# A two-layer graph kernel: the rows are dealt to the quadrants in lots of 1280, and the second layer's pieces become 640 columns wide

## The edit

Each quadrant of 32 partitions now owns one lot of 1280 rows and columns of the graph, where before it owned 512 of each half of the first 4096 and 256 of the last 1024. The order of rows in PSUM, in `res`, in the output and in the second layer's `f` follows from that. In the first layer the flipped panel is read through a view with one more level (`j t c` where it was `t c`); the number and size of its matmuls stay. In the second layer:

- a group is 4 pieces of 5120 elements for each partition (8 row blocks x 640 columns) where it was 5 of 4096; there are 7 places where there were 9; each piece is 20 column blocks of matmuls that write 256 columns each;
- each quadrant's share of a piece is 2 DMAs with rows of 2560 bytes, where it was mostly 1 DMA with rows of 2048 bytes, or of 1024 bytes in the fifth piece;
- 3 pieces are turned before `f` is there, where 4 were;
- in the last group the first 256 rows are finished first (a bank of their own for the others), each of the last two pieces is loaded and turned in two halves of 320 columns, and the output is made and stored for 256 rows at a time.

```diff
-    HT = 16
-    MAIN = 2 * HT
+    MAIN = 32
     REST = TILES - MAIN
     ALL = PANELS * CHUNKS
 
-
     GW = 512
     GROUPS = N // GW
-    HALVES = 5
-    UNITS = GROUPS * HALVES
-    SLOT = 2 * CHUNK
-    SLOTS = 9
+    PW = 640
+    PIECES = 4
+    UNITS = GROUPS * PIECES
+    BLOCKS = PW // BLK
+    SLOT = 8 * PW
+    SLOTS = 7
...
-        def flipped_main(i):
+        def flipped(i):
             at = i * CHUNKS % RING * CHUNK
-            return big[:, at:at + 4 * CHUNK].rearrange("p (a t c) -> p a t c", a=2, t=HT)
-
-        def flipped_rest(i):
-            at = (i * CHUNKS % RING + 4) * CHUNK
-            return big[:, at:at + CHUNK].rearrange("p (t c) -> p t c", t=REST)
+            return big[:, at:at + CHUNKS * CHUNK].rearrange("p (j t c) -> p j t c", j=4, t=10)
 
         def piece(n):
             at = n % SLOTS * SLOT
-            return big[:, at:at + SLOT].rearrange("p (b c) -> p b c", b=8 if n % HALVES < 4 else 16)
+            return big[:, at:at + SLOT].rearrange("p (b c) -> p b c", b=8)
 
...
+        LOT = N // 4
+
+        out_lots = out.rearrange("(j m) e -> j m e", j=4)
+        out_main = out_lots[:, 0:1024].rearrange("j (a s r k) e -> a r j k s e", a=2, s=4, r=G)
+        out_rest = out_lots[:, 1024:LOT].rearrange("j (s r k) e -> r j k s e", s=2, r=G)
+        adj_lots = adj.rearrange("(j m) c -> j m c", j=4)
+        adj_main = adj_lots[:, 0:1024].rearrange("j (a s r k) c -> a r j k s c", a=2, s=4, r=G)
+        adj_rest = adj_lots[:, 1024:LOT].rearrange("j (s r k) c -> r s k j c", s=2, r=G)
+
+        def sums(R, half):
+
+            return H[3] if R == GROUPS - 1 and half else H[R % 2]
 
...
-            s, r = divmod(c, G)
-            return 8 * r + 4 * v + s if v < 2 else MAIN + 2 * r + s
-
-        def strips(g, n):
-
-            R, j = n // HALVES, n % HALVES
-            place = piece(n)[BLK * g:BLK * g + BLK, :, :]
-            c, w = (j // 2 * SPLIT // 2 + g * 512, 512) if j < 4 else (SPLIT + g * 256, 256)
+            t, r = divmod(BLOCKS * v + c, G)
+            return 8 * r + t if t < 8 else MAIN + 2 * r + t - 8
+
+        def place_of(n):
+
+            R, j = divmod(n, PIECES)
+            return (R, j // 2, j % 2) if R < GROUPS - 1 else (R, j % 2, j // 2)
+
+        def parts(n):
+
+            return 2 if n >= UNITS - 2 else 1
+
+        def strips(g, n, part):
+
+            R, v, half = place_of(n)
+            w = PW // parts(n)
+            c = g * LOT + v * PW + part * w
+            place = piece(n)[BLK * g:BLK * g + BLK, :, part * w:part * w + w]
             if R < 8:
-                rows_of = adj[0:SPLIT].rearrange("(a m r k) c -> a r k m c", a=2, m=16, r=G)[R // 4, R % 4]
-                m = slice(j % 2 * 8, j % 2 * 8 + 8) if j < 4 else slice(0, 16)
-                return [(place, rows_of[:, m, c:c + w])]
-            rows_of = adj[SPLIT:N].rearrange("(m r k) c -> r k m c", m=8, r=G)
-            if j < 4:
-                return [(place, rows_of[2 * (R - 8) + j % 2][:, :, c:c + w])]
-            return [(place[:, 8 * r:8 * r + 8, :], rows_of[2 * (R - 8) + r][:, :, c:c + w]) for r in range(2)]
-
-        def loaded(n):
-
-            return sum(4 * 16 * (2 if m % HALVES == 4 and m // HALVES >= 8 else 1)
-                       for m in range(n % SLOTS, n + 1, SLOTS))
+                return [(place[:, 4 * j:4 * j + 4, :], adj_main[R // 4, R % 4, 2 * half + j][:, :, c:c + w])
+                        for j in range(2)]
+            return [(place[:, s:8:2, :], adj_rest[2 * (R - 8) + half, s][:, :, c:c + w]) for s in range(2)]
+
+        def there(n, part):
+            return last_full[n - UNITS + 2] if part else unit_full[n % SLOTS]
+
+        def loaded(n, part):
+
+            return (1 if part else n // SLOTS + 1) * 4 * 2 * 16
 
         def panels_before(n):
 
-            return PANELS - 3 + (2 * n + 1) // CHUNKS
-
-        SP_ALONE = (7, 8)
-        FIRST = 4
+            return PANELS - 3 + (((n + 1) * SLOT - 1) // CHUNK) // CHUNKS
+
+        SP_ALONE = (6,)
+        FIRST = 3
 
...
+                for part in range(parts(n)):
+                    for g in range(4 if n in SP_ALONE else 2):
+                        for dst, src in strips(g, n, part):
+                            sp.dma_start(dst, src).then_inc(there(n, part), 16)
+            for r in range(2):
+                sp.wait_ge(obuf_ready, GROUPS + r)
+                for j in range(2):
+                    dst, src = last_rows(r, j)
+                    sp.dma_start(dst, src).then_inc(stored_last, 16)
...
-                pe.wait_ge(flipped, (i + 1) * CHUNKS)
-                main, rest = flipped_main(i), flipped_rest(i)
+                pe.wait_ge(chunk_flipped, (i + 1) * CHUNKS)
+                panel = flipped(i)
 
                 def to_main(b, r, a):
                     p = slice(BLK * r, BLK * r + BLK)
-                    return pe.matmul(H[r][HALF * a:HALF * a + HALF, :], t_sb[p, i % 2, b, :], main[p, a, :, b * BLK:(b + 1) * BLK],
+                    return pe.matmul(H[r][HALF * a:HALF * a + HALF, :], t_sb[p, i % 2, b, :], panel[p, :, 4 * a:4 * a + 4, b * BLK:(b + 1) * BLK],
...
-                                     rest[p, :, b * BLK:(b + 1) * BLK], start=(i == 0 and b < 2 and r % 2 == 0),
+                                     panel[p, :, 8:10, b * BLK:(b + 1) * BLK], start=(i == 0 and b < 2 and r % 2 == 0),
...
+            def last_out(r):
+
+                R = GROUPS - 1
+                pe.wait_ge(fT_ready, R + 1)
+                pe.wait_ge(nT_ready, R + 1 + r)
+                if r == 0:
+                    pe.wait_ge(o1_ready, R)
+                    pe.wait_ge(o2_ready, R)
+                to = (TR, LATE)[r]
+                pe.matmul(to[:, 0:P], fT[:, R % 2, r, :], w1T[:, :], start=True, stop=True)
+                for s in range(2):
+                    n = 2 * r + s
+                    mm = pe.matmul(to[:, (4 + s) * E:(4 + s + 1) * E], nT[:, R % 2, n * P:(n + 1) * P], w2T[:, :],
+                                   start=True, stop=True)
+                mm.then_inc(out_psum, 1)
+
+            turned = 0
+            for n in range(UNITS):
+                R, v, half = place_of(n)
+                j = n % PIECES
+                if j == 0 and R >= 2:
                     pe.wait_ge(nT_ready, R - 1)
-                for j in range(HALVES):
-                    v, n = j // 2, R * HALVES + j
-                    if R == 0 and j % 2 == 0:
-                        pe.wait_ge(f_ready, G * v + G if v < 2 else 2 * G + 1)
-                    pe.wait_ge(unit_t_full, n + 1)
-                    blocks = 16 if j < 4 else 8
-                    rows_in = slice(j % 2 * 256, j % 2 * 256 + 256) if j < 4 else slice(0, GW)
-                    for c in range(blocks):
-                        if n == UNITS - 1 and c == blocks // 2:
-                            pe.wait_ge(unit_t_full, n + 2)
-                        a = HALF * (c % 2)
-                        mm = pe.matmul(H[R % 2][a:a + HALF, rows_in], f_sb[:, column_tile(v, c), :],
-                                       piece(n)[:, :, c * BLK:(c + 1) * BLK], start=(j == 0 and c < 2),
-                                       stop=(j == HALVES - 1 and c >= blocks - 2), skip_group_check=True)
-                    mm.then_inc(unit_used, 1)
-                    if j == 1:
-                        group_out_t(R)
-                        if R:
-                            group_out(R - 1)
-            group_out(GROUPS - 1)
+                if n == 0:
+                    pe.wait_ge(f_ready, G)
+                if n == 2:
+                    pe.wait_ge(f_ready, 2 * G + 1)
+                lead = j == 0 or R == GROUPS - 1 and j == 2
+                for c in range(BLOCKS):
+                    if c % (BLOCKS // parts(n)) == 0:
+                        turned += 1
+                        pe.wait_ge(unit_t_full, turned)
+                    if n == 0 and c == 4 * G:
+                        pe.wait_ge(f_ready, 2 * G)
+                    a = HALF * (c % 2)
+                    mm = pe.matmul(sums(R, half)[a:a + HALF, 256 * half:256 * half + 256],
+                                   f_sb[:, column_tile(v, c), :], piece(n)[:, :, c * BLK:(c + 1) * BLK],
+                                   start=(lead and c < 2), stop=(v == 1 and c >= BLOCKS - 2), skip_group_check=True)
+                mm.then_inc(unit_used, 1)
+                if j == 1:
+                    group_out_t(R)
+                    if R:
+                        group_out(R - 1)
+                if n == UNITS - 2:
+                    last_out(0)
+            last_out(1)
 
...
-                until = min(UNITS, R * HALVES + max(8, 13 - R))
+                until = min(UNITS, R * PIECES + max(6, 10 - R))
...
-                act.wait_ge(unit_used, (R + 1) * HALVES)
+                act.wait_ge(unit_used, (R + 1) * PIECES - (2 if R == GROUPS - 1 else 0))
...
+                        if R == GROUPS - 1 and r == 1:
+                            act.wait_ge(unit_used, UNITS)
```

(89 more changed lines are left out.)

## The program it belongs to

```python
N, E = 5120, 64
h = relu(layernorm(x))                       # x is [N, 64]
e = p * ((diag[:, None] * h) @ W) + h        # W, diag and p differ for users and items
h = layernorm(adj @ (adj.T @ e)) * gamma + beta + h      # adj is [5120, 5120]
x = x + h
h = relu(layernorm(x))
n = (adj @ h) / (adj.sum(axis=1, keepdims=True) + 1)
out = x + concat([h, n], axis=1) @ W1.T
```

## The kernel as it stood

| what | value |
| --- | --- |
| time, median of 3 (range) | 681.23 us (679.58 to 681.98) |
| the profiled execution, its time and its span | 681.76 us, 680.0 us |
| TensorE matmuls busy | 604.5 us, 89% of the span |
| VectorE busy | 510.7 us, 75% |
| VectorE, turning the second layer's pieces (L836) | 51 instructions, 220.1 us, 4344 ns each |
| bytes moved by DMA | 214.90 MB, mean 316 GB/s |
| packets of DMA | 178809; 137252 under 2 KB |

### Its profile

One profiled execution on the slowest core, in us unless ns is written; L12 is line 12 of the kernel. 1 busy time (PEld: TensorE's weight loads), 2 busy tenths in 40 slices (PEclk: granted clock), 3 DMA queues, 4 the chain that ended last, 5 costly groups with the idle time before them and its releaser, 6 DMA issues. The chain is left out here.

```text
span 680.0 us, 16169 instructions
## 1 busy us (share of the span) xinstructions
PE 604.5 (89%) x7390; PEld 381.0 (56%) x7390; DVE 510.7 (75%) x310; ACT 111.5 (16%) x389; POOL 56.2 (8%) x79
## 2 busy tenths in 40 slices
PE   5879999999999999999999899988787757878675
PEld 4646666666666666666655596644554534445342
DVE  8996666666666696666679789599998878778783
ACT  5212222222222222211114040000000000000000
POOL 2910000000000000000000022001101101010020
PEclk9999999999999999999998988989999999878898
DMA  9999999999999999999999999999999999999990
GB/s 241 349 349 349 342 342 343 338 341 343 337 325 321 297 294 294 288 293 292 299 227 236 297 264 227 369 365 374 358 360 362 360 357 359 357 359 353 362 310 8
DMA packets 178809, 214.90 MB, mean 316 GB/s; under 512 B 12572, under 2 KB 137252, under 8 KB 178740
## 3 DMA queue, kind: packets, MB, share of 16 engines
q1 hardware_dynamic: 142912, 160.76, 76.0%
q10 hardware_dynamic: 34260, 51.79, 23.8%
q0 software_dynamic: 1568, 1.31, 0.6%
HBM read 211.21 MB, written 1.31 MB: 313 GB/s over the span
## 5 line engine op out<-in xcount | busy, mean ns | idle before, releaser
L807 DVE STREAM_TRANSPOSE big<-big 128x2048 f32<-128x2048 f32 x100 | 223.8, 2284 | 97.2 <-PE TT L435 97.2
L836 DVE STREAM_TRANSPOSE big<-big 128x4096 f32<-128x4096 f32 (+1 forms) x51 | 220.1, 4344 | 32.4 <-DMA big<-in_adj_dram 32.3
L593 PE MATMUL H<-big,e_sb 128*64 128x256 f32 (+1 forms) x1440 | 196.1, 429 | 49.0 <-DVE big L836 46.4
L593 PEld LDWEIGHTS H<-big,e_sb 128*64 128x64 f32 x1440 | 110.2, 146 | 130.6 <-DVE big L836 48.4
L435 PE MATMUL TT<-big,e_sb 128*64 128x256 f32 x1600 | 178.6, 382 | 4.6 <-DMA big<-in_adj_dram 3.5
L458 PE MATMUL H<-big,t_sb 32*64 32x512 f32 x2560 | 177.9, 590 | 0.0
L435 PEld LDWEIGHTS TT<-big,e_sb 128*64 128x64 f32 x1600 | 114.7, 138 | 60.7 <-DMA big<-in_adj_dram 5.2
L667 ACT COPY t_sb<-TR 32x126 f32<-32x126 f32 x320 | 81.7, 255 | 271.9 <-PE TR L447 267.6
L465 PE MATMUL H<-big,t_sb 32*64 32x256 f32 x1280 | 105.2, 375 | 3.2 <-issue 3.2
L458 PEld LDWEIGHTS H<-big,t_sb 32*64 32x64 f32 x2560 | 92.3, 131 | 18.6 <-DVE big L807 6.2
L465 PEld LDWEIGHTS H<-big,t_sb 32*64 32x64 f32 x1280 | 50.0, 131 | 56.7 <-issue 28.3
(11 more groups left out here) (130 smaller groups left out, 195.7 us busy)
## 6 DMA issues: line engine op xcount, KB each, us to landing
big<-in_adj_dram SPq DMA_DIRECT2D x100, 1024.0 KB, 12.2
big<-in_adj_dram SPq DMA_DIRECT2D x100, 512.0 KB, 17.5
big<-in_adj_dram ACTq DMA_DIRECT2D x92, 512.0 KB, 17.5
big<-in_adj_dram SPq DMA_DIRECT2D x8, 256.0 KB, 15.2
big<-in_adj_dram ACTq DMA_DIRECT2D x8, 256.0 KB, 15.2
big<-in_x_dram SPq DMA_DIRECT2D x5, 256.0 KB, 5.8
res<-cen ACTq DMA_DIRECT2D x16, 64.0 KB, 5.8
out_dram<-obuf POOLq DMA_DIRECT2D x32, 32.0 KB, 5.4
```

The lines of the kernel that those rows point to most:

```text
L593: mm = pe.matmul(H[R % 2][a:a + HALF, rows_in], f_sb[:, column_tile(v, c), :], piece(n)[:, :, c * BLK:(c + 1) * BLK], start=(j == 0 and c ...
L807: dve.transpose(blocks, blocks).then_inc(flipped, 1)
L836: dve.transpose(blocks, blocks).then_inc(unit_t_full, 1)
```

## A guess before measuring

TensorE was taken to bound the first layer, and full DMA engines the stretch from about 425 to 663 us. 681.2 + 2.3 (restart) - 3 (rate) - 3.9 (end) = 676.6 us; forecast 676.8, range 671.5 to 682.5.

## Measured

Run time went up by 3.9%.

The changed kernel took 709.08 us (median of 4 runs, 699.86 to 709.89), the kernel before 680.4 us (677.97 to 681.98): a ratio of 1.0394, 95% interval 1.0302 to 1.0486. It is 28.7 us slower, where 676.8 us had been forecast. The ratios of this document leave out runs that lie over 1.5% above the fastest of their kernel, while the medians count all runs.

A forecast was written before the change was run, and what follows sets the result against it.

The forecast's parts named there:

- The rate of the load: Second layer's load: rows of 2560 bytes should give some 363 GB/s against about 359, about 3 us less over 240 us.
- The restart of the load after the stretch between the layers: Between the layers: 0.52 MB less loaded ahead (1.4 us), first place free 0.9 us later; together 2.3 us more.
- The end: After the last loaded byte: less transposing, matmuls, copying, output work and stores, as only a half piece follows; 3.9 us less.
- No change in the first layer: First layer: bound by TensorE, busy 380.66 of 390 us; matmuls keep number and size, so nothing expected.
- The way to the other side that was named: Load rate loses one per cent (2.4 us), first-layer matmuls another (about 3 us): about 685 us; chance of slower 0.16.

## Review

### Why the prediction was wrong

**The main cause was not in the sum at all.** The changed kernel took 709.1 us against 680.4 before, and the largest part of that, 17.5 us, goes when one expression is put right: with the scalar engine issuing its DMAs up to ten pieces ahead of a group's start (early issue), as it already did for the first group, in place of six from the fifth group on, the changed kernel took 691.5 us. The scalar engine both copies a group's sums and issues half of the loads, those for partitions 64 to 127. It blocks on the end of the group before it copies, 16.4 us in the trace of the changed kernel and 8.8 in that of the kernel before, and in that time its queue lives on what was issued before. The kernel before had three pieces of the next group issued by then, the changed one two. Two are not enough: from 642 to 646 us the sync queue had 88.6% of the 16 engines' time and the scalar queue 16.2%, and together they moved 215 GB/s in place of some 340. At the end (680 to 688 us) the scalar queue was still loading, nearly alone, at 218 GB/s; its last bytes landed at 696.2 us, those of the sync queue at 688.6. With early issue the two ended together, at 675.9 and 675.6. The converse confirms it: the kernel before, with one piece less of lead from its seventh group on and nothing else changed, rose from 681.1 to 699.5 us, and the last bytes of its two queues landed 14.9 us apart.

The edit stood in the diff (`max(8, 13 - R)` of five to a group became `max(6, 10 - R)` of four to a group), and the prediction passed over it. The step that failed is this: the prediction read the full DMA engines of the kernel before (share 1.07) as one stream that sets the pace, and counted only when it restarts, its rate, and what follows its last byte. The load is two streams, for two halves of the partitions, and it is as late as the later of them; how long each is fed was put at nothing, and came to 17.5 us.

**The rate of the load** went the other way. The prediction had rows of 2560 bytes at some 363 GB/s, 3 us less. Even with early issue, the second layer's load ran at 346 to 349 GB/s, where the kernel before had 363 and 357. About 85 MB were still to be moved at 430 us (214.9 MB less 129.8), and at 347.5 in place of 360.5 GB/s that is about 9 us more. This second step that failed drew a straight line through the rates of rows of 1024 and 2048 bytes and read it beyond its end, for a change that also doubled the number of DMAs and dealt the rows anew. What of the change lowers the rate was narrowed down, not settled. Starting the strips at multiples of 2048 bytes again did nothing that shows (689.6 against 691.5 us). Rows of 2048 bytes from the same starts gave 7.5 us with early issue (684.0, ten runs from 671.5 to 687.4) and 11.9 us without (697.2 against 709.1), but the profiled executions of these two moved only 340 and 342 GB/s from 440 to 540 us, where kernels with rows of 2560 bytes and early issue moved 338 to 346. That there are two DMAs of 320 KB where there was mostly one of 512 KB, and that a quadrant's rows lie in lots, was left in all of these kernels and not tried alone.

**The restart of the load after the stretch between the layers**, put at 2.3 us more, had the right mechanism and was too small. Seven places of 5120 hold less than nine of 4096, and the first is free later: from 410 to 420 us the DMA engines moved 64 GB/s against 198 before. By 430 us the changed kernel had moved 130.20 MB, the kernel before 131.57 MB; the difference of 1.37 MB is 3.8 us at 359 GB/s.

**The end**, put at 3.9 us less behind the last byte, had the right sign and was too small. From the last byte of the adjacency to the end of the span it was 17.7 us before (662.3 to 680.0), 11.9 us in the changed kernel (696.2 to 708.1) and 12.6 with early issue: 5.8 and 5.1 us less. From the start of the last piece's transposes, which in the changed kernel began before the last byte was there, it was 17.0 us before (663.03 to 680.0) and 13.2 us afterwards:

```profile
694.93 5.56 DVE L874 STREAM_TRANSPOSE big<-big 128x2560 f32<-128x2560 f32 x2
...
698.66 4.54 PE L628 MATMUL H<-big,e_sb 128*64 128x256 f32 x40
...
703.24 0.37 ACT L770 COPY big<-H 128x256 f32<-128x256 f32 x1 [14.79 <-PE H L628]
...
705.57 0.86 ACTq L777 DMA_DIRECT2D out_dram<-obuf  x2
```

This is the end as a whole: a last piece in halves, one copy, half of the output's work, two stores. The halves have a part in it: with early issue and the last two pieces loaded and turned whole, the traced execution needed 17.6 us behind the last byte, of which 1.7 come from a lower granted clock in the last matmuls. In the time it didn't show (691.2 us whole, 691.5 in halves, with spreads of 16 and 11 us).

**No change in the first layer** held: 378.3 us of TensorE in the stretch from 20 to 410 us against 380.7, and 311 GB/s in both. No cost of the view with one more level shows.

**The way to the other side that was named** (a load rate one per cent lower, from the number of DMAs and the spread of addresses, and first-layer matmuls one per cent slower, 685 us) had the right place in its first half, and there about a quarter of the size (2.4 us against some 9); its second half didn't happen, and it missed the scalar queue.

Put together, as an estimate: 17.5 us for the scalar queue's lead, about 9 us for the rate, 3.8 us for the restart, less 5.1 us at the end, make 25.2 of the 28.7 us. The first term is a difference of medians, the others come from single traces, so the rest isn't assigned. (The prediction's own terms add up to 676.6 us; it forecast 676.8.)

### What to carry to other kernels

When an engine both computes and issues loads, its lead over the place where it blocks is a term of its own: count it in microseconds of load (pieces issued ahead, times the time of a piece) and hold it against the longest block plus the time from an issue to its first bytes. Here that was 16.4 us and then 5.7 until the scalar queue's next packets landed, 22.1 us in all, and two pieces of the next group, which are some 15 us of load for one half of the partitions (2.6 MB, at half of 340 GB/s; an estimate), were too few. With three pieces of 2.1 MB, some 17 us of load, and a block of 8.8 us the kernel before had enough. If two queues fill two halves of the partitions, look at them one by one; a short window that shows one queue at 90% and the other at 15% is the sign. And a change of a piece's size changes every constant that counts pieces: here `until` deserved more attention than the packet size.

### What the runs showed of the hardware

A full DMA share alone doesn't tell the rate. With one queue alone, for partitions 0 to 63 or 64 to 127, the share stood at 1.05 to 1.12 and the engines moved 199 to 218 GB/s; with both, at a share of 1.04 to 1.07, 332 to 363 GB/s. It is the half of the partitions that counts, and not the single queue: in the first layer the sync queue alone, with DMAs of 1 MB that fill all 128 partitions, moved up to 350 GB/s. The Trainium skill, page "SBUF — State Buffer", section "Door 1: The DMA port swizzle", states that partitions 0 to 63 lie on 8 of 16 ports, and gives 196 GB/s as measured for them in a transfer of 1 MiB; the 199 to 218 GB/s of the traces for one half agree with that roughly. Two queues with loads for the two halves, side by side, did reach 363 GB/s in the kernel before, so here they didn't stand in each other's way as one would read from the section "Can I just issue two DMAs to hit both halves?" of the same page of the Trainium skill, which gives 6% of gain as measured for two concurrent DMAs; the measurement decides for this kernel.

A queue that has run dry takes some microseconds to come back. In the changed kernel the next packets of the scalar queue (of 1024 bytes or more) landed 5.7 and 5.2 us after its first DMA was issued again (at 645.1 us after 639.4, at 678.4 after 673.2), in the kernel before with one piece less of lead 5.8 us (626.5 after 620.7).

A lead shorter by one piece from the seventh group on cost the kernel before 18.4 us, 2.7% of its time, though that piece is one of 5.8 us (2.1 MB at 363 GB/s): the loss comes back group by group, and once more at the end, where the scalar queue loaded alone for 14.9 us, at 204 GB/s from 666 to 676 us.

The time of one and the same kernel differs from run to run: 676.7 to 687.3 us for the kernel before (13 runs), 687.4 to 698.5 for the changed one with early issue (4), 671.5 to 687.4 for the one with early issue and rows of 2048 bytes (10). Differences of under 3 us between these kernels can't be read from four runs.
